# The first group's front in another order on TensorE, with eight extra products ahead of it

**Trace summary.** The page is one execution under the profiler, slowest core; times in us unless marked ns, Lnnn a source line. Parts: engine busy times, 40 slices in busy tenths (PEclk is TensorE's granted clock), DMA queues, the critical chain, the costliest instruction groups (busy, mean ns, idle before and its releaser), DMA issues.

```text
span 496.6 us, 8113 instructions
## 1 busy us (share of the span) xinstructions
PE 409.3 (82%) x2159; PEld 284.6 (57%) x2159; DVE 277.2 (56%) x932; ACT 214.4 (43%) x579; POOL 222.9 (45%) x238
## 2 busy tenths in 40 slices
PE   1989699899899989999998989997585399999700
PEld 0346477554687755468666546895333377777500
DVE  4577635768953567995265699564551044444400
ACT  2569425554953547494455749342120022222200
POOL 3003731030344566734445667877477035444630
PEclk9997959899799989979998997997589599999955
DMA  8402631391101125000100000010007868899135
GB/s 251 159 1 78 212 107 53 130 306 47 25 1 42 54 73 172 2 24 1 44 2 2 3 13 15 3 43 4 2 4 234 276 171 259 250 292 254 24 57 113
DMA packets 37076, 47.24 MB, mean 95 GB/s; under 512 B 10183, under 2 KB 31988, under 8 KB 36560
## 3 DMA queue, kind: packets, MB, share of 16 engines
q1 hardware_dynamic: 28416, 42.38, 27.2%
q0 software_dynamic: 8624, 4.43, 5.1%
HBM read 29.07 MB, written 36.16 MB: 131 GB/s over the span
## 4 chain that ended last, share of the span: by engine, by line
PE 46%; DVE 16%; DMA 13%; issue 8%; ACT 6%; POOL 6%; POOLq 1%; DVEq 0%; SPq 0%
DMA out<-zs,tab_s 11%; PE bank L1551 6%; PE bank L1658 5%; PE bank L1538 5%; PE bank L1651 4%; PE bank L1693 3%; PE bank L1511 3%; PE bank L1806 3%; POOL expert_rows L665 2%; PE bank L1757 2%; PE bank L1639 2%; DVE stats L1021 2%; POOL rstd L624 2%; PE bank L1744 1%; PE bank L1771 1%
## 5 line engine op out<-in xcount | busy, mean ns | idle before, releaser
L665 POOL DMA_INDIRECT expert_rows<-xf,slot_i x96 | 100.1, 1043 | 34.4 <-issue 26.6
L1070 DVE SCALAR_TENSOR_TENSOR conv<-raw,conv_w_s,conv 128x512 f32<-128x512 f32 x60 | 44.7, 750 | 16.8 <-ACT conv L823 15.4
L676 POOL TENSOR_TENSOR xdec<-xdt,e_end 128x512 f32<-128x512 f32 x15 | 20.7, 1382 | 67.5 <-issue 34.2
L1551 PE MATMUL bank<-xnt,w_in_s 128*128 128x512 f32 x80 | 42.1, 668 | 1.0 <-ACT xnt L804 1.0
L874 ACT ACTIVATE m_s<-bank,cum 128x128 f32<-128x128 f32 x128 | 35.0, 398 | 7.7 <-PE bank L1617 7.5
L683 POOL TENSOR_TENSOR y_off<-y_off,zs 128x512 f32<-128x512 f32 x12 | 18.1, 1506 | 38.4 <-DVE y_off L1212 38.4
L1658 PE MATMUL bank<-xdt,m_s 128*128 128x64 f32 x256 | 33.0, 286 | 2.5 <-DVE m_s L1187 2.5
L1658 PEld LDWEIGHTS bank<-xdt,m_s 128*128 128x128 f32 x256 | 32.9, 205 | 3.1 <-DVE m_s L1187 2.7
L764 POOL DMA_INDIRECT out<-zs,tab_s x13 | 20.1, 1548 | 26.1 <-DVE zs L1493 19.5
L764 POOL DMA_INDIRECT second_sum<-zs,tab_s x13 | 20.2, 1550 | 24.1 <-DVE zs L1493 12.4
L994 ACT ACTIVATE xdec<-bank 128x256 f32<-128x256 f32 x28 | 10.8, 385 | 45.4 <-PE bank L1900 45.4
(11 more groups left out here) (208 smaller groups left out, 910.4 us busy)
## 6 DMA issues: line engine op xcount, KB each, us to landing
m_s<-w_main SPq DMA_DIRECT2D x16, 496.0 KB, 3.5
expert_rows<-blank SPq DMA_DIRECT2D x8, 642.0 KB, 4.0
y_off<-expert_rows SPq DMA_DIRECT2D x22, 160.5 KB, 3.4
expert_rows<-blank SPq DMA_DIRECT2D x4, 802.5 KB, 8.9
raw<-w_main SPq DMA_DIRECT2D x6, 496.0 KB, 3.8
conv<-w_main SPq DMA_DIRECT2D x6, 496.0 KB, 3.6
x_s<-x SPq DMA_DIRECT2D x4, 512.0 KB, 4.4
out<-o_s SPq DMA_DIRECT2D x4, 512.0 KB, 2.9
```

The lines of the kernel that those rows point to most:

```text
L665: pool.indirect_dma_start(out=rows_dram, out_offset=bass.IndirectOffsetOnAxis(ap=slot_i[:, b, t, k:k + 1], axis=0), in_=xf[:, b, t, :], in ...
L1070: dve.scalar_tensor_tensor(out=conv[:, c, :], in0=raw[:, c, j:j + GROUP], scalar=conv_w_s[:, c, j:j + 1], in1=conv[:, c, :], op0=ALU.mult, ...
L1551: ins = pe.matmul(DD[c % 2][:], w_in_s[:, k, INNER + c * P:INNER + (c + 1) * P], xnt[:, k, :], start=(k == 0), stop=(k == KD - 1))
```

**Old kernel.**

- median of 3 runs: 497.94 us (493.72 to 500.59)
- profiled execution, its own time: 498.51 us
- its span in the profile: 496.6 us
- TensorE busy: 409.3 us (82%), 2159 matmuls
- VectorE busy: 277.2 us (56%)
- ScalarE busy: 214.4 us (43%)
- GpSimd busy: 222.9 us (45%)
- mean granted TensorE clock: 0.893

**Reference program.**

```python
x = x + _L0_attn_ref(_layernorm(x), ...)          # the part below
x = x + _L0_xattn_ref(_layernorm(x), ctx_1024)
x = x + _L0_ffn_ref(_layernorm(x), ...)

# in _L0_attn_ref
zxbcdt = xn @ in_proj_w.T
z, xBC, dt = ...                                   # 512, 640 and 8 columns
xBC = silu(conv1d(xBC, conv_w) + conv_b)           # 4 taps along the sequence
xs, Bm, Cm = ...                                   # 512, 64 and 64 columns
dt = softplus(dt + dt_bias)
A = -exp(A_log)
y = _ssd(xs * dt[..., None], dt * A, Bm, Cm)       # needs cumulative sums of dt * A
y = y + D_skip[None, None, :, None] * xs
yg = y * silu(z)
```

**Modification.** For the first group, TensorE runs eight products of constants into the banks `B[0]` and `B[1]` ahead of the transposes, projects dt behind chunk 0 in place of behind chunk 4, and makes the cumulative sums ahead of the gate's projection. VectorE does `dt_before` ahead of the taps of chunk 0 and `dt_after` ahead of those of chunk 1; ScalarE's exponential follows chunk 0. The later groups keep their order.

```diff
@@ -43,6 +43,7 @@
 SB = [(0, 128), (128, 256), (256, SHARED)]
 EPS = 1e-5
 RING, BUF = 8, 4
+WARM = 8
 PEEL = TOP + 1
 HALF, WIDE = HEADS // 2, INNER // 2
 BEFORE_GATE_ROOT, BEFORE_FRONT_ROOT, BEFORE_LAST_ROOT = 4, 6, 6
@@ -844,9 +845,10 @@
 
             def front(g):
                 channels(g)
-                for c in range(CB):
+                raw_x(g, 0)
+                small_exp(g)
+                for c in range(1, CB):
                     raw_x(g, c)
-                small_exp(g)
                 conv_act(g, 0)
                 conv_act(g, 1)
                 gate_z(g)
@@ -1137,13 +1139,11 @@
                     dve.tensor_scalar(skip_diag[:, c, :], ident, skip_w_s[:, c:c + 1], None, ALU.mult).then_inc(s_diag.sem, 1)
                 dve.tensor_copy(lt_b[:], lt).then_inc(s_small.sem, 1)
                 dve.tensor_copy(ones_b[:], ones).then_inc(s_small.sem, 1)
+                dt_before(g)
                 conv_taps(g, 0)
-                conv_taps(g, 1)
-                dt_before(g)
-                conv_taps(g, 2)
-                conv_taps(g, 3)
-                conv_taps(g, 4)
                 dt_after(g)
+                for c in range(1, CB):
+                    conv_taps(g, c)
                 scan_in(g)
 
             def scan_in(g):
@@ -1530,7 +1530,7 @@
 
                     if t == 0:
                         pe.wait_ge(s_raw.sem, s_raw.of(g))
-                    if t == 1:
+                    if t == 1 and g:
                         pe.wait_ge(s_dtv.sem, s_dtv.of(g, 1))
                     if t >= 2:
                         pe.wait_ge(s_z.sem, s_z.of(g, t - 1))
@@ -1545,6 +1545,8 @@
                     pe.wait_ge(s_w_in.sem, s_w_in.of(0))
                 if c == 0:
                     pe.wait_ge(s_xnt.sem, s_xnt.of(g))
+                if g == 0 and c == 1:
+                    pe.wait_ge(s_dtv.sem, s_dtv.of(g, 1))
                 if c >= 2:
                     pe.wait_ge(s_raw.sem, s_raw.of(g, c - 1))
                 for k in range(KD):
@@ -1553,7 +1555,8 @@
                 ins.then_inc(m_x.sem, 1)
 
             def project_dt(g):
-                pe.wait_ge(s_raw.sem, s_raw.of(g, CB - 1))
+                if g:
+                    pe.wait_ge(s_raw.sem, s_raw.of(g, CB - 1))
                 for t in range(TILES):
                     for k in range(KD):
                         ins = pe.matmul(DD[1][:, t * HEADS:(t + 1) * HEADS], xnt[:, k, t * P:(t + 1) * P],
@@ -1580,21 +1583,30 @@
                 ins.then_inc(t_b.sem, 1)
 
             def front(g):
+
+
+                pe.wait_ge(s_const.sem, s_const.of(0))
+                for n in range(WARM):
+                    pe.matmul(B[n % 2][:], ident, cs[:, 0:4 * P], start=True, stop=True)
                 turn_in(g)
-                for c in range(CB):
+                project_x(g, 0)
+                project_dt(g)
+                for c in range(1, CB):
                     project_x(g, c)
-                project_dt(g)
+                decay_sums(g)
                 project_z(g)
                 token_major(g)
-                scan_in(g)
-
-            def scan_in(g):
+                b_times_c(g)
+
+            def decay_sums(g):
 
                 pe.wait_ge(s_dt.sem, s_dt.of(g))
                 a_all = a_s[:].rearrange(flat)
                 pe.matmul(C[1][:, 0:TH], le, a_all, start=True, stop=True).then_inc(m_cum.sem, 1)
                 pe.matmul(C[1][:, TH:2 * TH], ones, a_all, start=True, stop=True).then_inc(m_cum.sem, 1)
                 pe.matmul(C[1][0:TH, 2 * TH:2 * TH + P], a_all, le, start=True, stop=True).then_inc(m_cum.sem, 1)
+
+            def b_times_c(g):
 
                 pe.wait_ge(c_moved.sem, c_moved.of(g))
                 pe.wait_ge(s_btok.sem, s_btok.of(g))
@@ -1602,6 +1614,10 @@
                     ins = pe.matmul(C[0][:, t * P:(t + 1) * P], conv[0:STATE, CB - 1, t * P:(t + 1) * P],
                                     c_t[:, t * P:(t + 1) * P], start=True, stop=True)
                 ins.then_inc(m_g.sem, 1)
+
+            def scan_in(g):
+                decay_sums(g)
+                b_times_c(g)
 
             def rows(g, t):
```

**Effect.** The edit cost 1.2% of the run time.

| | before | changed |
|---|---|---|
| median | 497.69 us (4 runs, 493.72 to 500.59) | 503.15 us (4 runs, 502.09 to 507.28) |
| profiled execution, its own time | 498.51 us | 504.22 us |
| its span in the profile | 496.6 us | 502.4 us |
| mean granted TensorE clock | 0.893 | 0.887 |

The ratio is 1.0124, with a 95% interval of 1.0071 to 1.0176: slower by 1.2%, about 6 us.

The account below looks back on a forecast made before the run. The prediction took the first 42 us to be bound by TensorE waiting for what it needs, not by its speed; +3.8 - 1.9 + 0.4 - 0.9 = +1.4 us gave 499.3 us, range 494.5 to 503.5.

Parts of the forecast that it names:

- The products end near 14.0 us, hold the transposes back by 3.8 us and delay the chunks by as much.: First group's front, TensorE: eight products, about 9 us, delay transposes ready at 10.17 us; chunks begin near 18.0 us.
- the 4.0 that were to stay: First group's front: ScalarE's copies keep the time from first transpose to first chunk at 4.0 us.
- The faster chunks give back 1.9 us.: First group's projection chunks: 4.5 passes run at the raised clock, each 0.42 us shorter, 1.9 us in all.
- the clock held through the transposes ahead of the chunks: Condition on the 1.9 us given back: TensorE's raised clock lasts through the thin stretch of transposes.
- dt only changes place, and the rest of the order costs the token-major transposes 0.4 us.: First group: dt's products cost nothing extra; sums ahead of the gate and series ahead of taps add 0.4 us.
- The sums, made early, save 0.9 us between the transposes and the rows.: From token-major transposes to the scan's first rows: 5.5 us loses the wait for sums and their copies, some 0.9 us.
- no change that counts: Whole kernel: the sum of +1.4 us is 0.3%; within 2% was given chance 0.93.
- The case that was to be worst: TensorE's clock stays at 1.2 GHz for products and chunks: about 510 us, slower by over 2%, chance 0.04.
- the kernel ends as late as its front does: Whole kernel: the first group's front delay, +1.4 us, was taken as the change in total time.

**Why the prediction was right and wrong.**

The main cause of the measured slowdown is the new order in the first group's front. The new order without the products measured a ratio of 1.0161 (1.0075 to 1.0247), the eight products with the old order 1.0024 (0.9993 to 1.0056), both together 1.0124. More than 502 us were taken by 4 of 36 executions of the kernel before, by none of 10 with the products alone, and by 11 of 13 with the new order (with eight products, four or none, or with the first group's gate tiles in the other bank). Which half of the order does it is not settled: the series and the sums moved alone measured 1.0023 with 4 of 10 executions over 502 us, dt's products moved alone 0.9997 with 7 of 11.

In the traces of the kernel before and of the changed one, most of the loss is seen in the front: the scan's first rows (the first products made from the cumulative sums) start 4.44 us later (45.87 against 41.43 us), and of the 5.8 us by which the span is longer, 4.35 are there on VectorE at 50 us. In the front both halves share it: with the products alone the rows were 2.24 us late, with the order alone 2.22.

The prediction added up four terms along the front. Measured, they are:

- *The products end near 14.0 us, hold the transposes back by 3.8 us and delay the chunks by as much.* The delay of the chunks came out right: they began at 18.00 us and not 14.17, 3.83 later. Behind it are two misses that cancel, which is luck: the transposes began 4.36 us later (14.53 against 10.17), and from there to the chunks it took 3.47 us and not the 4.0 that were to stay. The pace was as put in: five slow passes at 0.92 us each and the next ten at 0.47.
- *The faster chunks give back 1.9 us.* Right: with the products alone the way from the chunks to the token-major transposes took 19.73 us, before 21.80, which is 2.07 us less, and the clock held through the transposes ahead of the chunks, as the prediction had made its condition.
- *dt only changes place, and the rest of the order costs the token-major transposes 0.4 us.* This step failed: with products and order that way took 21.43 us, 1.70 more than with the products alone. Behind chunk 4, dt's products kept TensorE at work while ScalarE read chunk 4 out of the bank that the gate's first tile writes. Moved behind chunk 0, they leave that wait bare (0.75 us, released by ScalarE), and bring a new one of 0.28 us for VectorE to read dt; the sums, 0.9 us, now stand ahead of the gate too. In one execution with the first group's gate tiles in the other bank the bare wait was gone and the transposes came 0.55 us sooner after the last chunk.
- *The sums, made early, save 0.9 us between the transposes and the rows.* This step failed by more. The size was right where the clock held: with the order alone that way took 4.58 us and with four products 4.57, against 5.46 before. In the changed kernel it took 6.44, 0.98 us more than before and not 0.9 less, because TensorE's clock fell to 1.2 GHz at 40.7 us, inside that way, and in the kernel before at 42.2, behind it. The prediction had asked for the clock's rise and not for its next fall. Why it fell there is not shown: in the one trace of the products alone and the one of the order alone it did not fall there.

With the measured terms the sum is 3.83 - 2.07 + 1.70 + 0.98 = 4.44 us; the forecast was 1.4 us and "no change that counts". The terms are differences between marks of the traces, so they add up by construction. Of the 3.0 us missing in the forecast, 1.3 are in the third term and 1.9 in the fourth. The median of 503.15 us lies just inside a range that reached to 503.5, but the call of no change was wrong: the interval of the ratio, 1.0071 to 1.0176, excludes it. The case that was to be worst, a clock that does not rise for the products, didn't happen.

The prediction also took it that the kernel ends as late as its front does. For the changed kernel's trace that holds roughly, and for others it does not: the order alone was 2.2 us late at the rows and its span ended 1.0 us ahead of before, and with four products the rows were 0.3 us late and the span ended 5.9 us behind.

What stays open: the order alone and the order with four products measured medians of 503.7 and 504.3 us, more than their fronts explain. Two traces show how: with four products, slow stretches of TensorE's clock came some 7 us later in the second and third group's scans and cost about 2.7 us in each, and with the gate's tiles in the other bank the delay grew there by 3.8 and 2.7 us. Why the new order meets this in more executions is not shown, nor how much of it the changed kernel's untraced executions have.

**What to carry to other kernels.**

Products of constants ahead of a waiting stage are free only until its first input arrives: eight put the first chunk off by 3.8 us, four did not at all (14.08 us against 14.17 without any) and ran that chunk as fast, though behind dt's short products the clock fell again and the kernel's median was no better (504.33 us). Before moving a small product out from between two large ones, look at what it covers: ask which bank the next product writes and who is still reading it. And when one part of the front is made faster or thinner, follow TensorE's clock to its next fall, since the same 6.8 us at 1.2 GHz cost about 0.3 us beside full VectorE and ScalarE and 2.7 us where TensorE was the bound. Last, a front that is on time in the trace is not yet a faster kernel: compare the delay at a mark in every group.

**What the runs showed of the hardware.**

Sixteen passes of the same products took 9.51, 9.96 and 8.71 us in three kernels that began them at 5.18, 5.20 and 5.38 us: the clock's rise came at another point each time. The Trainium skill, page "TensorE: Matmul & The Clock Gate", section "What's actually happening", says that the window over which the monitor behind the clock gate looks is free-running and isn't reset when a kernel starts, so that the point of the rise varies; these three durations agree that it varies.

dt's sixteen short passes are recorded as 1.85 us of busy TensorE, yet with dt behind chunk 0 and the sums ahead of the gate the clock fell behind them in three of four traces (from 21.0 us with the new order and no products), and chunks 1 to 4 took 8.83 us in place of 7.13. So a stretch that the records call busy was followed by a fall. And the falls keep their place in the work from group to group: in the kernel before they begin at 131.0, 216.3 and 301.6 us, 85.3 us apart, nearly what a group takes (the same exponential of the scan starts at 130.0, 215.4 and 301.0 us). With four products and the new order the harmful place came in the second group and in the third (138.7 and 227.5 us).
